# The first chunk of an attention-like layer: x loaded ahead of K, four rows' scales at once, three value tiles side by side

**Profile.** One profiled execution on the slowest core, in us unless ns is written; L12 is line 12 of the kernel. 1 busy time (PEld: TensorE's weight loads), 2 busy tenths in 40 slices (PEclk: granted clock), 3 DMA queues, 4 the chain that ended last, 5 costly groups with the idle time before them and its releaser, 6 DMA issues.

```text
span 1303.1 us, 20168 instructions; the slowest of 8 cores (1300.1 to 1303.1 us)
## 1 busy us (share of the span) xinstructions
PE 1241.9 (95%) x6050; PEld 588.4 (45%) x6050; DVE 925.6 (71%) x2230; ACT 423.7 (33%) x584; POOL 170.8 (13%) x94
## 2 busy tenths in 40 slices
PE   0699999999999999999999999999998999999996
PEld 0244455454554554444444444444443444444442
DVE  2476587488686886976787687587758777877745
ACT  1332242142332423322422332242143344434442
POOL 2000100100101001002001100100112222322222
PEclk9999999999999999999999999999999999999998
DMA  9998321321403314113204403323964544344231
GB/s 174 198 178 145 107 97 34 106 81 33 144 19 87 109 37 127 56 50 113 97 1 127 124 10 85 101 75 53 192 174 133 124 123 147 115 130 124 89 130 65
DMA packets 95451, 133.99 MB, mean 103 GB/s; under 512 B 67552, under 2 KB 67552, under 8 KB 92528
## 3 DMA queue, kind: packets, MB, share of 16 engines
q1 hardware_dynamic: 92176, 109.64, 27.9%
q0 software_dynamic: 3168, 23.07, 10.7%
HBM read 97.53 MB, written 42.21 MB: 107 GB/s over the span
## 4 chain that ended last, share of the span: by engine, by line
PE 93%; DVE 3%; DMA 2%; issue 1%; ACT 0%; POOL 0%; another core or an unknown queue 0%; DVEq 0%; ACTq 0%; POOLq 0%; SPq 0%
PE ps_o L401 35%; PE ps_s L357 34%; PE ps_k L417 8%; PE ps_v L447 8%; PE ps_r L432 8%; DMA xa<-xin 2%; DVE xrT L689 1%; DVE zb L699 0%; DVE sto L587 0%; DVE sto L588 0%; POOL x1b L326 0%; DVE st L587 0%; DVE st L588 0%; ACT ln1T L468 0%
## 5 line engine op out<-in xcount | busy, mean ns | idle before, releaser
L401 PE MATMUL ps_o<-V_sb,gT 128*128 128x512 bf16 x2112 | 460.4, 380 | 2.4 <-DMA V_sb<-vv 2.4
L357 PE MATMUL ps_s<-ln1T,K_sb 128*128 128x512 bf16 (+2 forms) x2304 | 446.5, 357 | 1.4 <-ACT ln1T L468 1.4
L357 PEld LDWEIGHTS ps_s<-ln1T,K_sb 128*128 128x128 bf16 x2304 | 225.9, 98 | 220.9 <-issue 4.4
L401 PEld LDWEIGHTS ps_o<-V_sb,gT 128*128 128x128 bf16 x2112 | 206.3, 98 | 250.4 <-issue 4.6
L501 ACT ACTIVATE gT<-ps_s 128x512 bf16<-128x512 f32 (+2 forms) x288 | 158.1, 549 | 272.8 <-PE ps_s L357 272.6
L636 DVE TENSOR_TENSOR tmp<-gT 128x512 f32<-128x512 bf16 (+2 forms) x279 | 188.1, 676 | 54.1 <-ACT gT L501 34.5
L311 POOL TENSOR_TENSOR yb<-yb,xr 128x1024 f32<-128x1024 f32 x33 | 78.9, 2392 | 828.3 <-ACT yb L479 828.3
L644 DVE TENSOR_TENSOR acc<-acc,tmp 128x512 f32<-128x512 f32 (+2 forms) x279 | 177.1, 635 | 0.9
L417 PE MATMUL ps_k<-xkT,Wk_sb 128*128 128x512 bf16 x512 | 113.7, 383 | 3.7 <-ACT rl L528 3.7
L447 PE MATMUL ps_v<-Wv_sb,kaT 128*128 128x512 bf16 x512 | 115.7, 379 | 0.0
L432 PE MATMUL ps_r<-Wr_sb,xrT 128*128 128x512 bf16 x512 | 115.7, 379 | 0.0
(11 more groups left out here) (68 smaller groups left out, 623.8 us busy)
## 6 DMA issues: line engine op xcount, KB each, us to landing
xa<-xin SPq DMA_DIRECT2D x32, 512.0 KB, 5.3
xr<-xin SPq DMA_DIRECT2D x32, 512.0 KB, 4.3
x1s<-yb SPq DMA_DIRECT2D x32, 512.0 KB, 2.9
x1b<-x1s SPq DMA_DIRECT2D x32, 512.0 KB, 3.2
out<-x1b SPq DMA_DIRECT2D x32, 512.0 KB, 2.6
ln2d<-ln2b SPq DMA_DIRECT2D x33, 256.0 KB, 2.0
K_sb<-kT POOLq DMA_DIRECT2D x8, 1024.0 KB, 37.3
V_sb<-vv POOLq DMA_DIRECT2D x8, 1024.0 KB, 89.1
```

Of the source, the lines that this page charges most:

```text
L357: i = pe.matmul(ps_s[use % 3][:, 0:COLS[c]], K_sb[:, o + d * 512:o + d * 512 + 128], ln1T[:, d * 512:d * 512 + COLS[c]], start=(d == 0), s ...
L401: i_ = pe.matmul(ps_o[n % 2][:, h * 512:(h + 1) * 512], gT[:, s * 512 + o:s * 512 + o + 128], V_sb[:, s * D + h * 512:s * D + (h + 1) * 51 ...
```

**Old kernel.**

| | before |
|---|---|
| time, median of 3 runs | 1305.54 us |
| the profiled execution | 1304.13 us, span of its slowest core 1303.1 us |
| TensorE busy | 1241.9 us, 95% of the span |
| VectorE, ScalarE, GpSimd busy | 71%, 33%, 13% |
| chain of waits that ended last | TensorE 93%, VectorE 3%, DMA 2% |
| TensorE's busy tenths, first three of 40 slices | 0, 6, 9 |
| bytes moved, first four slices | 174, 198, 178, 145 GB/s |
| granted clock, mean of each core | 0.994 to 0.997 |
| granted clock of the profiled core at 100 to 120, 120 to 150 and 150 to 180 us | 0.99, 0.95, 1.00 |

**Computes.**

```python
def attn(x):                                   # K, V: 4096 x 1024
    scores = einsum('bld,sd->bls', x, K)
    g = gelu(scores, approximate=False)
    w = g / norm(g, axis=-1) * sqrt(4096)
    return einsum('bls,sv->blv', w, V)

def ffn(x):                                    # W_r, W_k, W_v: 1024 x 1024
    x_prev = x shifted by one row, zero first
    xr = mu_r * x + (1 - mu_r) * x_prev
    xk = mu_k * x + (1 - mu_k) * x_prev
    return sigmoid(xr @ W_r.T) * (square(relu(xk @ W_k.T)) @ W_v.T)

x = inputs                                     # 4 x 8192 x 1024, float32
x = x + layernorm(attn(layernorm(x)))
x = x + layernorm(ffn(layernorm(x)))
```

**Modification.** x's first four tiles are loaded by two queues into the residual's buffers (`xr`, `yb`), and K's first block is issued when two of them have landed. VectorE takes the statistics of the four tiles and works out their four roots in one series of instructions; ScalarE and VectorE normalise two tiles each; TensorE transposes them into four banks, and VectorE copies these out. The second chunk's rows are loaded behind K's first block and normalised and transposed ahead of the first chunk's value stage. The first chunk's first three value tiles go through the keys side by side, four steps of each at a time (eight at the end); the second of them lies in `ps_e`, over two of the scores' banks. The norm's sums are taken at the ninth step. VectorE takes the second statistics of the first chunk's last two tiles ahead of the second chunk's squares. A gelu on a small tile is put at the head of ScalarE's work.

```diff
+            ps_e = ps(ectx, "ps_e", [128, 1024], F32)
+        SIDE = 3
+        x0 = [xr[0], xr[1], yb[0], yb[1]]
+        lnb0 = [ln1b[0], ln1b[1], ln2b[0], ln2b[1]]
+        first_bank = [ps_o[0].bitcast(BF16)[:, 0:1024], ps_o[0].bitcast(BF16)[:, 1024:2048],
+                      ps_t, ps_o[1].bitcast(BF16)[:, 0:1024]]
+        FIRST_ORDER = [2, 0, 3, 1]
+        def ln1_x(c, i):
+            return yb[i - 2] if c == 1 and i >= 2 else xa[(BASE[c] + i) % 2]
+        def ln1_rows_in(c, i):
+            return lnb0[i] if c == 1 else ln1b[(BASE[c] + i) % 2]
+        def attn_bank(n):
+            return (ps_o[1], ps_e)[n] if n < 2 else ps_o[n % 2]
...
-            sp.dma_start(out=xa[0], in_=xin[0:128, :]).then_inc(s_xa[0], 16)
-            sp.dma_start(out=xa[1], in_=xin[128:256, :]).then_inc(s_xa[1], 16)
+            sp.dma_start(out=xr[0], in_=xin[0:128, :]).then_inc(s_xr[0], 16)
+            sp.dma_start(out=yb[0], in_=xin[256:384, :]).then_inc(s_x0[0], 16)
...
+            sp.wait_ge(s_k[0], 16)
+            for i in range(2):
+                load_xa(1, i)
+            for i in range(2, NT[1]):
+                sp.wait_ge(s_n0, 2)
+                sp.dma_start(out=yb[i - 2], in_=rows(1, i)).then_inc(s_x0[i - 2], 16)
+            for i in range(NT[1]):
+                transpose_ln1(1, i)
...
+            pool.wait_ge(s_xr[0], 16)
+            pool.wait_ge(s_xr[1], 16)
             for j in range(8):
                 pool.dma_start(out=K_sb[:, j * 4096:(j + 1) * 4096],
                                in_=kT[j * 128:(j + 1) * 128, :]).then_inc(s_k[j], 16)
...
-                pe.wait_ge(s_n1, i + 1)
-                if i >= 1:
-                    pe.wait_ge(s_evt, i)
+                if i >= 2:
+                    pe.wait_ge(s_n0, i - 1)
+                else:
+                    pe.wait_ge(s_n1, i + 1)
                 for ci in range(8):
-                    i_ = pe.transpose(ps_t[:, ci * 128:(ci + 1) * 128],
-                                      ln1b[i % 2][:, ci * 128:(ci + 1) * 128], ident)
+                    i_ = pe.transpose(first_bank[i][:, ci * 128:(ci + 1) * 128],
+                                      lnb0[i][:, ci * 128:(ci + 1) * 128], ident)
                 i_.then_inc(p_tr, 1)
...
+            def values(c, w, keys):
+                n = BASE[c] + w
+                o = 128 * w if w < TILES[c] else COLS[c] - 128
+                bank = attn_bank(n)
+                for s in keys:
+                    if s == (8 if c == 0 else 28) and w == 0:
+                        square_sums(c)
+                    if c == 0 and w == 0 and s % 4 == 0:
+                        pe.wait_ge(s_v[s // 4], 16)
+                    if w == 0:
+                        pe.wait_ge(s_gel, c * NSB + s + 1)
+                    for h in range(2):
+                        i = pe.matmul(bank[:, h * 512:(h + 1) * 512],
+                                      gT[:, s * 512 + o:s * 512 + o + 128],
+                                      V_sb[:, s * D + h * 512:s * D + (h + 1) * 512],
+                                      start=(s == 0), stop=(s == NSB - 1))
+                    if s == NSB - 1:
+                        i.then_inc(p_o, 1)
...
+            for i in FIRST_ORDER:
                 transpose_first(i)
...
+                if c == 1:
+                    pe.wait_ge(s_yat, 2)
                 for s in range(NSB):
                     scores(c, s)
+                if c == 0:
+                    pe.wait_ge(s_gel, NSB)
+                    for j in range(6):
+                        for w in range(SIDE):
+                            values(0, w, range(4 * j, 4 * j + 4))
+                    for w in range(SIDE):
+                        values(0, w, range(24, NSB))
+                    pe.wait_ge(s_yat, 1)
+                    values(0, 3, range(NSB))
+                    continue
...
+            def first_rows(i):
+                act.wait_ge(s_ln0, 1)
+                act.activation(out=lnb0[i], in_=x0[i], func=AF.Identity,
+                               bias=st0[:, 24 * i + 21:24 * i + 22],
+                               scale=st0[:, 24 * i + 20:24 * i + 21]).then_inc(s_n1, 1)
...
+            act.dma_start(out=xr[1], in_=xin[128:256, :]).then_inc(s_xr[1], 16)
+            act.dma_start(out=yb[1], in_=xin[384:512, :]).then_inc(s_x0[1], 16)
+            act.wait_ge(s_ones, 1)
+            act.activation(out=warm, in_=ones, func=AF.Gelu).then_inc(s_warm, 1)
             for i in range(2):
-                ln1_rows(0, i)
-            for i in range(NT[0]):
-                ln1_out(i)
-                if i + 2 < NT[0]:
-                    ln1_rows(0, i + 2)
+                first_rows(i)
...
+                if c == 0:
+                    for i in range(NT[1]):
+                        ln1_rows(1, i)
+                    attn_rows(0, 0)
+                    attn_rows(0, 1)
+                    ln2_rows(0, 0)
+                    attn_rows(0, 2)
+                    ln2_rows(0, 1)
+                    continue
...
+            def first_stats():
+                for i, landed in enumerate((s_xr[0], s_xr[1], s_x0[0], s_x0[1])):
+                    dve.wait_ge(landed, 16)
+                    moments(st0[:, 24 * i:24 * i + 24], x0[i])
+                col = st0.rearrange("p (t k) -> p t k", k=24)
+                m, q, v, sh, y0 = [col[:, :, k:k + 1] for k in (12, 13, 14, 15, 16)]
+                a, y1, a2, r, b = [col[:, :, k:k + 1] for k in (17, 18, 19, 20, 21)]
+                stepped(dve.tensor_scalar(out=v, in0=q, scalar1=EPS, scalar2=256.0,
+                                          op0=ALU.add, op1=ALU.mult))
...
+                dve.scalar_tensor_tensor(out=b, in0=m, scalar=-1.0, in1=r,
+                                         op0=ALU.mult, op1=ALU.mult).then_inc(s_ln0, 1)
+                dve.wait_ge(s_ln0, 1)
+                for i in (2, 3):
+                    dve.tensor_scalar(out=lnb0[i], in0=x0[i],
+                                      scalar1=st0[:, 24 * i + 20:24 * i + 21],
+                                      scalar2=st0[:, 24 * i + 21:24 * i + 22],
+                                      op0=ALU.mult, op1=ALU.add).then_inc(s_n0, 1)
...
+            def first_columns(i):
+                dve.wait_ge(p_tr, FIRST_ORDER.index(i) + 1)
+                dve.tensor_copy(out=ln1T.rearrange("p (d k) -> p d k", k=512)
+                                [:, :, i * 128:(i + 1) * 128],
+                                in_=first_bank[i].rearrange("p (d k) -> p d k", k=128)
+                                ).then_inc(s_evt, 1)
...
-            for i in range(NT[0]):
-                ln1_stats(0, i)
+            first_stats()
+            for i in FIRST_ORDER:
+                first_columns(i)
...
+                if c == 1:
+                    ln2_stats(0, 2)
+                    ln2_stats(0, 3)
...
+                if c == 0:
+                    for i in range(NT[1]):
+                        ln1_stats(1, i)
+                    l2_rows(0)
+                    attn_stats(0, 0)
+                    attn_stats(0, 1)
+                    ln2_stats(0, 0)
+                    attn_stats(0, 2)
+                    ln2_stats(0, 1)
+                    continue
```

More of the change, by code:

```diff
@@ L87, in build_program @@
         s_xa = [sem(f"ld_xa{i}") for i in range(2)]
+        s_x0 = [sem(f"ld_x0_{i}") for i in range(2)]
         s_xr = [sem(f"ld_xr{i}") for i in range(2)]
@@ L98, in build_program @@
         s_identz, s_ident, s_ones = sem("ident_zero"), sem("ident"), sem("ones")
+        s_warm, s_ln0, s_n0 = sem("gelu_table"), sem("first_scales"), sem("first_rows_dve")
         s_x1, s_out = sem("x1_rows"), sem("out_rows")
@@ L112, in build_program @@
         ones = sb(ctx, "ones", [128, 2], BF16)
+        warm = sb(ctx, "warm", [128, 2], BF16)
+        st0 = sb(ctx, "st0", [128, 4 * 24], F32)
         mur_sb = sb(ctx, "mur_sb", [128, 8], F32)
@@ L138, in build_program @@
             ps_o = [ps(actx, f"ps_o{i}", [128, 1024], F32) for i in range(2)]
+        with ExitStack() as ectx:
+            ps_e = ps(ectx, "ps_e", [128, 1024], F32)
[11 more added lines that the diff above has]
+            return (ps_o[1], ps_e)[n] if n < 2 else ps_o[n % 2]
         with ExitStack() as bctx:
@@ L180, in load_xa @@
                 n = BASE[c] + i
-                if n >= 2:
-                    sp.wait_ge(s_n1, n - 1)
+                if c > 1:
+                    sp.wait_ge(s_n1, n - 3)
                 sp.dma_start(out=xa[n % 2], in_=rows(c, i)).then_inc(s_xa[n % 2], 16)
@@ L208, in transpose_ln1 @@
                 n = BASE[c] + i
-                sp.wait_ge(s_n1, n + 1)
+                sp.wait_ge(s_n1, n - 1)
                 if i == 0:
@@ L213, in transpose_ln1 @@
                 if i < TILES[c]:
-                    sp.dma_start_transpose(out=dst[:, :, i * 128:(i + 1) * 128], in_=ln1b[n % 2]
+                    sp.dma_start_transpose(out=dst[:, :, i * 128:(i + 1) * 128], in_=ln1_rows_in(c, i)
```

(100 more changed lines are left out.)

**Effect.** Change in run time: -1.6%.

The changed kernel took 1284.47 us (median); the kernel before took 1305.54 beside it. The ratio is 0.9837, 95% interval 0.9824 to 0.9849: about 21 us faster. Some executions of any kernel fall in a slower state of the chip, with a lower granted clock on one die or both, and the times and ratios in this document leave them out. The profiled execution took 1284.64 us, its slowest core 1283.6.

A forecast was written before the change was run, and what follows sets the result against it. TensorE, busy 95% of the span, was taken as the bound; V's last block at 120 us, 22.5 of matmuls and about 2.5 put the second chunk near 145, 19 us gained: 1287 us, range 1281 to 1297.

The forecast's parts named there:

- Scores begin near 27 us, with x's last tile at 15: First chunk's start: x's fourth tile lands at about 15 us and scores begin near 27, 20 us earlier.
- the allowance for K beside it: Load of x at the start: 2 MB, some 11 us, ahead of most of K, last tile at about 15 us.
- The 12 us from landing to first score: First chunk, after x's last tile: statistics, one root, rows, four transposes and copies take another 12 us.
- K hardly holds the scores up: First chunk's scores: K came within 69 us, its last block would be wanted at 75.
- With a single tile TensorE would wait for V nearly to the old time: First chunk's values: with one tile at a time, waiting for V would lose nearly all of the saving.
- V's last block stays at 119 to 121 us: V's load: the queues carry about the same bytes, so its last block still lands at 119 to 121 us.
- The strongest way to no gain: Chunk two's x loads and transposes push V's last block 20 us back, VectorE's late squares delay chunk two: 1310 us.
- A wait of about 4 us for V's last block: First chunk's values, three tiles side by side: V costs TensorE only about 4 us, at the last block.
- 104 matmuls, 22.5 us, and 2.5 us for new waits and a clock dip: From V's last block to the second chunk: 104 matmuls remain instead of 200, 22.5 us, plus about 2.5.
- The late squares fit under the second chunk's scores: Second chunk: its late squares should just fit under its scores; what follows is unchanged.
- The sum: Second chunk's start: 120 + 22.5 + about 2.5, near 145 us against 164.03 before, 19 us gained.

**Why the prediction was right.**

The main cause, outright: V's last block lands at 119 us in the kernel before and after the change alike, and the second chunk can't begin until the work that needs this block is done. Before, that was 8 matmuls of the first value tile and three whole tiles, 200 matmuls; with three value tiles side by side it is 104. The 96 fewer take 20.7 us at 0.216 us each (17.26 us for 80 of them at full clock), and the second chunk begins 20.5 us sooner. The earlier start of the scores (24.69 us instead of 47.00) is what lets TensorE do the other matmuls by then. Neither half alone makes the kernel measurably faster. In the table, "half of K's bytes" means that only K's first four blocks were loaded and used for both halves of the keys, so that V came 24 to 25 us sooner:

| kernel | first score | last V block landed | waits for V | second chunk begins | time, us |
|---|---|---|---|---|---|
| before | 47.00 | 119.0 | 2.4 | 164.03 | 1305.5 |
| the change | 24.69 | 119.2 | 3.3 | 143.56 | 1284.5 |
| change, value tiles one after the other | 24.07 | 120.6 | 17.8 | 165.56 | 1306.8 |
| change, scores held until K's fifth block | 50.79 | 119.8 | 0 | 165.11 | 1306.1 |
| one after the other, half of K's bytes | 23.89 | 95.2 | 2.6 | 140.00 | 1280.7 |
| side by side, half of K's bytes | 25.11 | 95.3 | 0 | 138.84 | 1279.4 |
| change, K not held back for x | 29.56 | 121.3 | 2.3 | 145.48 | 1286.0 |

(The landing is the last issue plus the longest time to landing. The kernel before took 1307.3 and 1307.8 us beside the experiments; the ratio of one after the other is 1.0012, 0.9981 to 1.0044, that of the held scores 0.9991, 0.9981 to 1.0002. The held scores began 3.8 us later than before the change; from first score to second chunk that kernel was 2.7 us shorter, so side by side alone may be worth that much.)

The fifth line shows that V sets it: one after the other is no slower in itself, for with V 25 us sooner it loses only a wait of 2.6 us and some clock behind that. No run leaves out the smaller parts of the change (the second chunk's rows ahead of the values, the norm's sums at the ninth step, the gelu at the head of ScalarE's work); the 20.7 us of the matmuls leave them nothing of the gain, but whether it could be had without them was not tried.

Point by point:

- *Scores begin near 27 us, with x's last tile at 15.* It was 24.69, with the last tile at 12.6 (issued at 1.49, 11.1 to landing). Loading 2 MB at the 198 GB/s of the page before was about right; the allowance for K beside it was too large, since K was issued only at 8.78. The 12 us from landing to first score was 12.1. The earlier start is all in the landing: from the start of the last tile's statistics to the first score it takes 10.3 us (14.41 to 24.69), 8.9 before (38.15 to 47.00), so the common root and the four banks didn't shorten that stretch. What they save against four roots in the new load order was not tried.
- *Most of the early start is the early issue of x.* With K issued at 2.0 us and not held back scores still began at 29.56, so 17.4 of the 22.3 us come from issuing four tiles by 1.5 us, instead of the third at 12.3 with all of K and V issued ahead of it; holding K back gives the other 4.9. These 4.9 us are not shown to be worth any time (ratio 0.9835, the change 0.9837): TensorE waited for V in either case, 3.29 us with K held back and 2.30 without.
- *K hardly holds the scores up.* None of TensorE's waits is for K; the scores took 57.2 us, 57.4 before. (The prediction put the moment at which K's last block is wanted at 75 us; from its own start at 27 it would be 77. Nothing hung on it.)
- *With a single tile TensorE would wait for V nearly to the old time.* With the tiles one after the other the second chunk began at 165.56 us, 164.03 before.
- *V's last block stays at 119 to 121 us.* 119.2. The strongest way to no gain, that the second chunk's loads and transposes beside K and V push V back by 20 us, did not come about: the transposes themselves were the ones to take longer. In the DMA view of the first 200 us, the last number the median time to landing, the kernel after has

```profile
ln1T<-ln1b SPq DMA_TRANSPOSE x2, 26.6
ln1T<-ln2b SPq DMA_TRANSPOSE x2, 3.5
```

  where the median was 4.4 us before; the second chunk needed them only at 143 us.
- *A wait of about 4 us for V's last block.* 3.29 us.
- *104 matmuls, 22.5 us, and 2.5 us for new waits and a clock dip.* From 119.43 to 143.56 it is 24.1 us, with no wait of TensorE in it. The 1.6 us over the 22.5 is the lower clock after the stall; the prediction's allowance of 2.5 was 0.9 too large. Stretches of the kernel after (busy time and count of each engine, then granted clock, DMA share and GB/s):

```profile
110.00:120.00 10.00, 6.71 (x32) 2.89 (x31) 0.00 (x0) 0.00 (x0) 0.00 (x0) 1.00 1.05 180
120.00:125.00 5.00, 5.00 (x17) 1.90 (x15) 2.32 (x7) 0.00 (x0) 0.00 (x0) 0.66 0.28 62
125.00:130.00 5.00, 5.00 (x25) 2.29 (x24) 3.53 (x12) 1.21 (x1) 2.33 (x1) 1.00 0.00 0
```

  TensorE stood 3.29 us, then did 17 matmuls in 5 us where the next stretch did 25. The other cores of the execution bear this out: on two of them, with waits of 3.21 and 2.79 us, the granted clock stayed at 1.00 from 118 to 130 us, and the same work took 22.4 us (119.19 to 141.63, 118.36 to 140.81); on the other six it took 23.9 to 24.1.
- *The late squares fit under the second chunk's scores.* They did. VectorE waited 2.41 us for the last residual and began the squares 16 us behind the scores' start, yet the norm's sums came at 197.46 us without a wait of TensorE. From the timelines of VectorE and TensorE after:

```profile
155.91 0.69 DVE L664 BATCH_NORM_STATS2 st<-yb 128x6 f32<-128x512 f32 x1 [2.41 <-POOL yb L356]
...
159.97 0.56 DVE L755 TENSOR_TENSOR acc<-gT 128x386 f32<-128x386 bf16 x1
...
185.38 12.25 PE L434 MATMUL ps_o<-V_sb,gT 128*128 128x512 bf16 x56
197.46 0.17 PE L415 MATMUL ps_s<-ones,tmp 128*128 128x1 bf16 x1
```

- *The sum.* The second chunk was put near 145 us, a gain of 19; it was 143.56, a gain of 20.5. The forecast of 1287 us was 2.5 us too long: 0.6 for V's last block, whose work began at 119.43 and not 120, 0.9 for the work behind it, and the rest is rounding and the spread of executions (1283.47 to 1286.39). The start, 2.3 us sooner than forecast, has no part in it: TensorE waited for V all the same.

**What to carry to other kernels.**

When an engine starts earlier but a long load sets when its last operand is there, count the work that stands behind that operand's landing: the earlier start is worth only what can be done ahead of it. Interleaving independent tiles by operand block moves work ahead of the landing, and an early start gives the time to do it; try the two together, since each alone may show nothing. Read both from the landing times of the load and the matmuls left at that moment, not from the idle share at the start.

**What the runs showed of the hardware.**

With the early start kept and the value tiles made one after the other, TensorE waited 2.1 to 3.6 us for each V block from the third on, and its granted clock fell to the lower of its two levels, 1.2 GHz. Stretches of that kernel (start and end, busy time and count of each engine, granted clock, DMA share, GB/s):

```profile
100.00:110.00 10.00, 3.91 (x12) 1.18 (x11) 1.56 (x10) 1.24 (x1) 0.00 (x0) 0.82 1.03 175
110.00:115.00 5.00, 2.60 (x8) 0.66 (x5) 0.00 (x0) 0.00 (x0) 0.00 (x0) 0.53 1.04 176
115.00:120.00 5.00, 3.57 (x8) 1.02 (x8) 0.00 (x0) 0.00 (x0) 0.00 (x0) 0.50 1.11 167
```

At 0.50 to 0.53 the 8 matmuls of a block took up to 3.6 us instead of 1.89, and this cost nothing as long as the next wait was for V: each block's matmuls were done 2.1 us or more before the next block landed, and at full clock TensorE would have waited longer by as much. Only at the last block it counted: the second tile began 3.3 us after the first one's last 8 matmuls did (120.85 to 124.12). The Trainium skill, "TensorE: Matmul & The Clock Gate", section "HAM oscillation — how this bites in real kernels", tells of a loop whose work on one slice is shorter than the wait for the next and which is throttled anew at every slice; this trace agrees, with 2.9 to 3.6 us for the 8 matmuls of each of the six blocks and 0.50 to 0.53 in those stretches, and with 1.00 all through 80 to 130 us in the kernel that had three tiles side by side and half of K's bytes, and no wait for V.

x moved beside K, if slowly. Before, the third tile, 512 KB issued at 12.3 us with all of K and V issued ahead of it, took about 17 us. With all four tiles issued by 1.5 us on two queues and K at 2.0 us the last two took 16 and 17 us each, but at the same time, and were there at 17.3 and 18.7 us. The Trainium skill, "DMA: Bandwidth & Descriptors", section "Queues, rings and completion order", says that each DMA engine goes round among the queues that have work; an x load that is at hand from the start moving on beside K is in line with this, though no run here shows the turns themselves.
